# Transposed attention weights in a PSUM bank of their own; q, k and the output projection's halves in turn through one bank; the q/k norm on GpSimd

**Profile.** One profiled execution on the slowest core, in us unless ns is written; L12 is line 12 of the kernel. 1 busy time (PEld: TensorE's weight loads), 2 busy tenths in 40 slices (PEclk: granted clock), 3 DMA queues, 4 the chain that ended last, 5 costly groups with the idle time before them and its releaser, 6 DMA issues.

```text
span 2380.7 us, 38426 instructions; the slowest of 8 cores (2366.1 to 2380.7 us)
## 1 busy us (share of the span) xinstructions
PE 2121.9 (89%) x12720; PEld 1003.4 (42%) x12720; DVE 1192.3 (50%) x1690; ACT 947.8 (40%) x1625; POOL 764.9 (32%) x601
## 2 busy tenths in 40 slices
PE   4999999999996778879999999967878799999998
PEld 2443223233233455554444444434555444444443
DVE  3414777777766777874221112147778742211236
ACT  2413776666753565553210111045555532101121
POOL 1000134445555455542510310124444325103111
PEclk9999999999997999989999999979889899999999
DMA  9604301110124300013860345200000139503449
GB/s 214 175 1 101 68 1 36 36 36 36 37 68 127 100 13 15 12 40 67 139 105 1 59 75 101 47 25 15 12 14 14 40 65 146 98 1 62 80 139 308
DMA packets 53403, 162.32 MB, mean 68 GB/s; under 512 B 6016, under 2 KB 6784, under 8 KB 52704
## 3 DMA queue, kind: packets, MB, share of 16 engines
q0 software_dynamic: 30560, 90.19, 21.4%
q1 hardware_dynamic: 20352, 61.29, 7.9%
q10 hardware_dynamic: 2304, 8.39, 0.9%
HBM read 199.70 MB, written 25.17 MB: 94 GB/s over the span
## 4 chain that ended last, share of the span: by engine, by line
PE 75%; DVE 10%; issue 7%; DMA 5%; ACT 3%; DVEq 0%; POOL 0%; ACTq 0%; SPq 0%; POOLq 0%
PE psum L1615 25%; PE psum L1635 10%; PE psum L572 9%; PE psum L903 6%; PE psum L559 5%; PE psum L464 5%; PE psum L962 3%; PE psum L361 2%; PE psum L579 2%; PE psum L1047 2%; PE psum L1005 2%; DVE wst L629 2%; DMA sf<-scr_s 2%; DVE nm L1118 1%; DMA w<-wv_a 1%
## 5 line engine op out<-in xcount | busy, mean ns | idle before, releaser
L1615 PE MATMUL psum<-h2T,w1b 128*128 128x512 bf16 x2752 | 596.6, 379 | 3.7 <-DVE z L1754 3.1
L1615 PEld LDWEIGHTS psum<-h2T,w1b 128*128 128x128 bf16 x2752 | 268.5, 98 | 327.0 <-issue 5.6
L629 DVE TENSOR_SCALAR wst<-psum 128x1024 bf16<-128x1024 f32 x256 | 310.9, 1223 | 96.2 <-PE psum L559 96.1
L1687 ACT ACTIVATE gel<-psum,b1g 128x512 f32<-128x512 f32 (+1 forms) x176 | 111.3, 683 | 608.9 <-PE psum L1615 608.8
L692 ACT ACTIVATE wst<-psum 128x1024 bf16<-128x1024 f32 x256 | 258.2, 1021 | 142.9 <-PE psum L559 142.9
L1237 ACT ACTIVATE attn<-psum,nm 128x640 bf16<-128x640 f32 (+4 forms) x256 | 185.9, 726 | 247.3 <-DVE nm L1118 244.0
L572 PE MATMUL psum<-wst,va 128*128 128x512 bf16 x1024 | 269.0, 382 | 12.0 <-DVE us L636 8.5
L1741 DVE SCALAR_TENSOR_TENSOR h4a<-psum,b1a,gel 128x512 bf16<-128x512 f32 x136 | 96.0, 747 | 362.2 <-ACT gel L1687 361.8
L1635 PE MATMUL psum<-w2b,h4a 128*128 128x512 bf16 x1088 | 240.3, 380 | 0.0
L1005 PE MATMUL psum<-kz,qr 128*128 128x128 bf16 (+1 forms) x752 | 161.2, 263 | 78.6 <-DVE atT L1111 78.1
L1491 POOL DMA_DIRECT2D w1b<-w_f x88 | 48.5, 552 | 535.3 <-PE psum L1615 530.6
(11 more groups left out here) (119 smaller groups left out, 2722.2 us busy)
## 6 DMA issues: line engine op xcount, KB each, us to landing
w1b<-w_f POOLq DMA_DIRECT2D x84, 512.0 KB, 5.4
w2b<-w_f POOLq DMA_DIRECT2D x22, 512.0 KB, 9.3
xr<-x SPq DMA_DIRECT2D x16, 512.0 KB, 6.9
scr_xn<-xr ACTq DMA_DIRECT2D x16, 512.0 KB, 5.4
yx<-scr_xn SPq DMA_DIRECT2D x16, 512.0 KB, 3.4
scr_s<-yx SPq DMA_DIRECT2D x16, 512.0 KB, 2.6
z<-scr_xn SPq DMA_DIRECT2D x16, 512.0 KB, 7.5
xf<-x POOLq DMA_DIRECT2D x16, 512.0 KB, 7.1
```

Source lines behind the costliest of these rows:

```text
L629: e.tensor_scalar(ws[:, i % 4, :], bank(k, 2 * (ring_item(i) % 3), 2), 0.0, None, ALU.max).then_inc(s["ev_dve"], 1)
L1615: ins = e.matmul(pair[:, nch * 512:(nch + 1) * 512], w[:, kk, ag * 128:(ag + 1) * 128], h2T[:, kk, half * 1024 + nch * 512:half * 1024 + ( ...
```

**Starting point.**

| what | value |
|---|---|
| time, three runs | 2384.46, 2466.98 and 2710.21 us |
| time of the profiled execution | 2382.22 us |
| its span on the slowest core (core 3) | 2380.7 us (2366.1 to 2380.7 over the cores) |
| TensorE busy, whole span | 2121.9 us (89%) |
| VectorE, ScalarE, GpSimd busy | 1192.3 us (50%), 947.8 us (40%), 764.9 us (32%) |
| chain that ended last, by engine | PE 75%, DVE 10%, issue 7%, DMA 5%, ACT 3% |
| PE waits for DVE and ACT, 1620 to 1860 us | 29.9 us for the copy of the transposed weights, 13.2 us for the exponential |

**Task.**

```python
xn = _layernorm(x)                                    # x: (8, 2048, 1024), one row of 8 per core
s  = _L0_attn_ref(xn, ...)                            # 16 heads, relu(q k) / sum, out projection, layer norm
f  = _L0_ffn_ref(xn, ...)                             # DEPTH = 2 of the layer below
x  = x + s * silu(f)

def _layer(x, wqkv, qs, ksc, wo, lg, lb, w1, b1, w2, b2):   # 8 heads of 64
    q, k, v = split(shift_token(x) @ wqkv)
    q, k = rotary_xpos(l2norm(q) * qs, l2norm(k) * ksc)
    o = local_attention(q, k, v)                      # causal, window 512, softmax
    x = x + o @ wo
    h = layernorm(shift_token(x)) * lg + lb
    a, g = split(h @ w1 + b1)
    return x + (a * gelu(g)) @ w2 + b2
```

**Change tried.** Bank 1 now holds the transposed weights of one unit, and no longer half of q and k. q and k go one after the other through bank 0: ScalarE squares each half and copies it to SBUF, and GpSimd multiplies the copy by the norm (VectorE did this from PSUM before). The output projection's halves go through bank 0 as well, one after the other, and the residual sum is split in two. The scores of a unit are now written in one go, ahead of the transposes of the unit two before it, and VectorE takes the maximum ahead of the copy. The cut diff:

```diff
-def out_bank(k, t):
-    return bank(k, 0 if t < NT - 1 else 2, 2)
-def turned(k, u):
-    return bank(k, score_bank(u), 2).bitcast(BF16)[:, 1280:1920]
+def out_bank(t, part):
+    return 0 if t < NT - 1 else 2 + part
+def turned(k):
+    return bank(k, 1).bitcast(BF16)[:, 0:640]
...
     def qk(t, j, part):
-        if j == 0 and part == 0:
...
+        if part == 0:
+            if j:
+                e.wait_ge(s["qc_set"], 2 * (T0 + t) + 1)
+            else:
+                e.wait_ge(s["zt_ev"], T0 + t + 1)
+                if t >= 1:
+                    e.wait_ge(s["qc_set"], 2 * (T0 + t))
+                elif l == 0:
+                    e.wait_ge(s["y_ev"], 14)
+                if t >= 4:
+                    e.wait_ge(s["d_set"], 2 * (T0 + t - 3))
+        ins = project(t, j, bank(k, 0), part)
...
     def out_project(t, part):
...
+        elif t < NT - 1:
+            e.wait_ge(s["d_set"], 2 * (T0 + t) + 1)
         for g in range(4):
-            ins = e.matmul(out_bank(k, t)[:, part * 512:(part + 1) * 512], oT[:, g, :],
-                           wo[:, g, part * 512:(part + 1) * 512], start=(g == 0), stop=(g == 3))
-        if part:
-            ins.then_inc(s["wo_mm"], 1)
+            ins = e.matmul(bank(k, out_bank(t, part)), oT[:, g, :], wo[:, g, part * 512:(part + 1) * 512],
+                           start=(g == 0), stop=(g == 3))
+        ins.then_inc(s["wo_mm"], 1)
...
-    def own_scores(u):
-        if span(u // 8) == 5:
-            if u >= 2:
-                e.wait_ge(s["e_set"], U0 + u - 1)
-            keys(u, 4, 1, False)
-            mask(u, 4, 1).then_inc(s["s5_mm"], 1)
     def weight_turn(u):
         e.wait_ge(s["x_set"], U0 + u + 1)
-        if u >= 2:
-            e.wait_ge(s["e_set"], U0 + u - 1)
+        if u >= 1:
+            e.wait_ge(s["e_set"], U0 + u)
...
             if is_tile(a):
+                if u + 2 < 128:
+                    e.wait_ge(s["x_set"], U0 + u + 1)
+                    scores(u + 2)
                 weight_turn(u)
-                if u + 2 < 128:
-                    scores(u + 2)
             if is_tile(a) and u >= 1:
                 weigh(u - 1)
             side(a, f"{h}A")
-            if is_tile(a) and u + 2 < 128:
-                own_scores(u + 2)
             side(a, f"{h}B")
...
 def t_vector(e, k, l, own, y_stats, y_finish):
...
-    def qk_norm(t):
-        e.wait_ge(s["rn_set"], T0 + t + 1)
-        if t >= 1:
-            e.wait_ge(s["tok_set"], T0 + t)
-        e.tensor_tensor(qk..., wide..., ss[:, 1, :]..., ALU.mult).then_inc(s["qk_set"], 1)
-    def residual(t):
-        e.wait_ge(s["wo_mm"], T0 + t + 1)
-        e.tensor_tensor(zt[:, t, :], zt[:, t, :], out_bank(k, t), ALU.add).then_inc(s["d_set"], 1)
+    def residual(t, part):
+        e.wait_ge(s["wo_mm"], 2 * (T0 + t) + part + 1)
+        half = zt[:, t, part * 512:(part + 1) * 512]
+        e.tensor_tensor(half, half, bank(k, out_bank(t, part)), ALU.add).then_inc(s["d_set"], 1)
...
             if is_tile(a):
+                if u + 2 < 128:
+                    top(u + 2)
                 evict(u)
             if h == 0:
                 if is_tile(a - 2):
-                    residual(a - 2)
+                    residual(a - 2, 1)
...
-            elif h == 5 and is_tile(a + 2):
-                qk_norm(a + 2)
-            elif h == 6 and is_tile(a + 2):
-                sines(a + 2)
+            elif h == 7:
+                if is_tile(a + 2):
+                    sines(a + 2)
+                if is_tile(a - 1):
+                    residual(a - 1, 0)
...
-            if is_tile(a) and u + 2 < 128:
-                top(u + 2)
...
 def t_scalar(e, k, l, own, y_rstd):
-    def square(t):
-        e.wait_ge(s["qk_mm"], 2 * (T0 + t + 1))
+    def move_out(t, j):
+        e.wait_ge(s["qk_mm"], 2 * (T0 + t) + j + 1)
         if t >= 1:
             e.wait_ge(s["tok_set"], T0 + t)
-        e.activation(sq, bank(k, 0, 2), AF.Square).then_inc(s["sq_set"], 1)
+        half = slice(j * 512, (j + 1) * 512)
+        e.activation(sq[:, half], bank(k, 0), AF.Square).then_inc(s["sq_set"], 1)
+        e.activation(qk[:, half], bank(k, 0), AF.Copy).then_inc(s["qc_set"], 1)
...
             elif h == 2:
+                if is_tile(a + 2):
+                    move_out(a + 2, 0)
...
             elif h == 3 and is_tile(a + 2):
-                square(a + 2)
+                move_out(a + 2, 1)
...
 def t_gpsimd(e, k, l):
+    def qk_norm(t):
+        e.wait_ge(s["rn_set"], T0 + t + 1)
+        e.wait_ge(s["qc_set"], 2 * (T0 + t + 1))
+        q3 = qk.rearrange("p (h d) -> p h d", h=16)
+        e.tensor_tensor(q3, q3, three(b["ss"], 2)[:, 1, :]..., ALU.mult).then_inc(s["qk_set"], 1)
...
         if is_tile(a + 2):
+            qk_norm(a + 2)
             rotate(a + 2)
```

More of the change, by code:

```diff
@@ L176 @@
     "zT_zero", "kz_zero", "sh_zero", "zb_set", "zt_mm", "zt_ev", "qk_mm", "v_mm", "v_ev", "sq_set", "ss_set",
-    "rn_set", "qk_set", "t2_set", "c_set", "tok_set", "qt_mm", "qt_ev",
-    "s_mm", "s5_mm", "m_set", "x_set", "t_mm", "e_set", "av_mm2", "on_set", "ot_mm", "ot_ev", "wo_mm", "d_set",
+    "rn_set", "qc_set", "qk_set", "t2_set", "c_set", "tok_set", "qt_mm", "qt_ev",
+    "s_mm", "m_set", "x_set", "t_mm", "e_set", "av_mm2", "on_set", "ot_mm", "ot_ev", "wo_mm", "d_set",
     "sh_in0", "sh_in1", "l_var", "l_rstd", "l_norm", "l_mul", "l_set", "ht_mm", "ht_ev",
@@ L885, in t_tensor @@
     masks = three(b["masks"], 2)
-    wide = bank(k, 0, 2)
     turn = three(bank(k, 2).bitcast(BF16), KT)
@@ L918, in qk @@
     def qk(t, j, part):
-        if j == 0 and part == 0:
-            e.wait_ge(s["zt_ev"], T0 + t + 1)
-            if t >= 1:
[L922 to L928, removed]
+        if part == 0:
[10 more added lines that the diff above has]
+        ins = project(t, j, bank(k, 0), part)
         if part:
@@ L957, in out_project @@
             if t + 3 < NT:
-                e.wait_ge(s["qk_set"], T0 + t + 4)
+                e.wait_ge(s["qc_set"], 2 * (T0 + t + 4))
             else:
-                e.wait_ge(s["d_set"], T0 + t)
+                e.wait_ge(s["d_set"], 2 * (T0 + t))
+        elif t < NT - 1:
+            e.wait_ge(s["d_set"], 2 * (T0 + t) + 1)
         for g in range(4):
-            ins = e.matmul(out_bank(k, t)[:, part * 512:(part + 1) * 512], oT[:, g, :],
-                           wo[:, g, part * 512:(part + 1) * 512], start=(g == 0), stop=(g == 3))
-        if part:
-            ins.then_inc(s["wo_mm"], 1)
+            ins = e.matmul(bank(k, out_bank(t, part)), oT[:, g, :], wo[:, g, part * 512:(part + 1) * 512],
+                           start=(g == 0), stop=(g == 3))
+        ins.then_inc(s["wo_mm"], 1)
     def h_turn(t):
@@ L975, in h_turn @@
         else:
-            e.wait_ge(s["d_set"], T0 + NT)
+            e.wait_ge(s["d_set"], 2 * (T0 + NT))
             e.wait_ge(s["ht_ev"], T0 + t)
@@ L1019, in scores @@
             e.wait_ge(s["x_set"], U0 + u - 1)
+        first = 0
         if n == 5:
@@ L1022, in scores @@
             mask(u, 0, 0)
-            first, last = 1, 4
-        else:
+            first = 1
+        if n < 5:
             keys(u, n - 1, 1, False)
             ins = mask(u, n - 1, 1)
-            first, last = 0, n - 1
-        while first < last:
-            m = min(last - first, 6 - (a - n + 1 + first) % 6)
+        while first < n - 1:
+            m = min(n - 1 - first, 6 - (a - n + 1 + first) % 6)
             ins = keys(u, first, m, True)
             first += m
+        if n == 5:
+            keys(u, 4, 1, False)
+            ins = mask(u, 4, 1)
         ins.then_inc(s["s_mm"], 1)
-    def own_scores(u):
-        if span(u // 8) == 5:
-            if u >= 2:
-                e.wait_ge(s["e_set"], U0 + u - 1)
-            keys(u, 4, 1, False)
-            mask(u, 4, 1).then_inc(s["s5_mm"], 1)
     def weight_turn(u):
         e.wait_ge(s["x_set"], U0 + u + 1)
-        if u >= 2:
-            e.wait_ge(s["e_set"], U0 + u - 1)
+        if u >= 1:
+            e.wait_ge(s["e_set"], U0 + u)
         for j in range(span(u // 8)):
-            ins = e.transpose(turned(k, u)[:, tile_rows(j)], attn[:, u % 3, tile_rows(j)], ident)
+            ins = e.transpose(turned(k)[:, tile_rows(j)], attn[:, u % 3, tile_rows(j)], ident)
         ins.then_inc(s["t_mm"], 1)
@@ L1110, in evict @@
             e.wait_ge(s["av_mm2"], U0 + u - 1)
-        e.tensor_copy(atT[:, u % 2, 0:w], turned(k, u)[:, 0:w]).then_inc(s["e_set"], 1)
+        e.tensor_copy(atT[:, u % 2, 0:w], turned(k)[:, 0:w]).then_inc(s["e_set"], 1)
     def top(u):
@@ L1115, in top @@
         e.wait_ge(s["s_mm"], U0 + u + 1)
-        if span(u // 8) == 5:
-            e.wait_ge(s["s5_mm"], 96 * l + u - 31)
         e.tensor_reduce(nm[:, u % 4:u % 4 + 1], bank(k, score_bank(u), 2)[:, 0:w], axis=AX.X, op=ALU.max,
@@ L1150, in squares @@
     def squares(t):
-        e.wait_ge(s["sq_set"], T0 + t + 1)
+        e.wait_ge(s["sq_set"], 2 * (T0 + t + 1))
```

(39 more changed lines are left out.)

**Estimate beforehand.** TensorE was taken as fullest, about 80% busy, VectorE 78%. Gains 2.7 + 0.6 + 0.4 less 1.6 gave 2.1 us a tile, times 32 tiles 67 us: from 2384 to 2317 us, stated as 2320, range 2265 to 2385 us.

**Effect.** New time over old: 1.0217, so slower.

The changed kernel took 2432.9, 2433.2, 2434.9 and 2437.2 us, against 2381.4 and 2384.5 us before: slower by a ratio of 1.0217, 95% interval 1.0192 to 1.0241.

A forecast was written before the change was run, and what follows sets the result against it.

The forecast's parts named there:

- The scores' wait for the copy goes: TensorE, fifth key tile's scores: waiting for the copy of the transposed weights, 29.9 of 240 us, disappears, 2.7 us a tile.
- The new wait for the first half's sum costs 1.6 us a tile: Output projection: second half waits for VectorE's first-half residual, last in unit 7 behind four sine products; 1.6 us a tile.
- 2.7 us of freed wait, 0.6 us of exponentials and 0.4 us of clock: 3.7 us a tile gained: TensorE's gains per tile: scores' wait gone 2.7 us, half the exponential wait 0.6 us, higher clock 0.4 us.
- The clock should rise a little: TensorE's granted clock, 0.87 to 0.91, rises with fewer stops; estimated gain 0.4 us a tile.
- ScalarE's copies and GpSimd's norm fit into idle time: ScalarE's extra copies, about 1.2 us a tile, and GpSimd's norm, about 2.4 us, fit into idle time.
- The strongest way to the other side is the rotation holding up the next tile's copy: Single q/k buffers: rotation delays ScalarE's next copy, ahead of exponentials; tile 2 us longer, 2450 us; slower by over 2%: 0.13.

**Why the prediction was wrong.**

The main cause of the slowdown is one new wait. The output projection's halves go through one PSUM bank, so the second half can start only when VectorE has added the first half to z, and that sum stood last in VectorE's unit 7 (a unit is one head's attention, eight to a tile), behind the copy of the transposed weights (0.48 us) and the four sine products (1.42 us). In the changed kernel TensorE waits for it in every tile, 25.5 us in 240 us. With this sum alone moved to the end of unit 6 the kernel took 2355.4 us instead of 2433, and with it moved ahead of the sine products 2356 us: two different ways of shortening the same wait, each worth 77 to 78 us. So without it the change would have been a gain of 1.2%. Part of the loss came through the clock: in the steady part of the streams the change made tiles with no stretch at half clock 0.5 us longer (21.66 instead of 21.13 us), and the mean tile 1.4 us (23.43 instead of 22.05 us, over all cores).

Point by point:

- **"The scores' wait for the copy goes."** Right: 29.9 us in 240 us before, none after.
- **"The new wait for the first half's sum costs 1.6 us a tile."** The wait was seen, and its size was too small. I counted little more than the sine products; the chain is copy, sines, sum and then the matmuls, and the trace shows waits of 2.54 us in tile after tile. What the move of the sum gave back is 78 us over 32 tiles, 2.4 us a tile; in tiles at the full clock it gave 2.1 us. By the 2.4 us this is 0.8 us a tile, 26 us in all, of the error.
- **"2.7 us of freed wait, 0.6 us of exponentials and 0.4 us of clock: 3.7 us a tile gained."** This is the step that failed worst. With the new wait out of the way the kernel was only 27 to 30 us faster than before: the stretches with attention got 42 us shorter (1.3 us a tile), and the first steps of the two streams 11.6 us longer. The freed wait had turned mostly into another: TensorE stood for exponentials 8.4 us in 200 us before (1660 to 1860 us), and 26.1 us with the sum moved to unit 6 (1630 to 1830 us). I had let that wait shrink by half; it about tripled. Within a tile at the full clock the exchange can be seen. From unit 4's transposes to unit 5's, and from there to unit 6's, TensorE took 2.38 and 2.65 us before, with waits of 0.8 and 1.5 us in them (0.3 and 1.1 us for the copy, 0.5 us each for an exponential). With the sum moved to unit 6 it took 2.42 and 2.56 us, with waits of 1.0 and 1.6 us, all for exponentials. Only behind unit 6's transposes did the freed wait bring time (6.3 us to the end of the tile before, 4.2 us then), and unit 1 grew by 0.7 us, where TensorE now waits for VectorE's product that finishes the attention. So of the 3.3 us a tile that I counted without the clock, 1.5 us came (21.13 to 19.59 us at the full clock). Why the exponentials end as late as they do is shown only in part: with one of them taken ahead of the copy of k as well, the first of the two stretches fell from 2.42 to 2.00 us, but the second rose from 2.56 to 2.66 us.
- **"The clock should rise a little."** Not to speak of in the changed kernel (0.91 in its steady stretch, 0.89 before), and its half-clock stretches cost more: 1.8 us a tile (23.43 less 21.66 us), against 0.9 us before (22.05 less 21.13 us). So this term, put at a gain of 0.4 us a tile, was a loss of 0.9 us. What the clock gives back has no fixed rate to the pause. With the sum ahead of the sine products half of the pause was left, the clock rose to 0.98, and of the 3.2 us a tile that came back 1.5 us were the wait and 1.6 us TensorE's own work, done at the higher clock. With the sum in unit 6 the whole pause was gone and the clock rose to 0.94 only. And it was 0.94 too with that pause left as it was and one exponential taken ahead of the copy of k.
- **"ScalarE's copies and GpSimd's norm fit into idle time."** Right for the norm in the steady tiles: in the changed kernel GpSimd's rotation behind it ended 2.4 us or more before ScalarE squared the next q, and the norm took 1.9 us. (With the norm back on VectorE the kernel took 2435 to 2439 us, no different, but there the norm took 2.06 us, so this run does not show it.) Roughly right for ScalarE: with one exponential taken ahead of the copy of k the kernel took 2422 us, 11 us less, and 2352 instead of 2355 us once the sum was in unit 6. Wrong for the first three steps of each stream, where no attention hides the chain through the q/k buffers: there the changed kernel lost 5.9 and 6.5 us, 12 of the 50 us, of which putting the norm back on VectorE took away 2.2 and 3.1 us. The rest may be the turns of q and k through one bank; no run separates it. I had allowed 3 us.
- **"The strongest way to the other side is the rotation holding up the next tile's copy."** In the changed kernel it did not: in its steady stretch ScalarE's squares wait for TensorE's matmuls (18.3 us in 240 us) and never for the rotation. The direction was lost on a term that I had in the sum as a small cost.

Taken together, 2433 minus the 2317 of the sum (forecast as 2320) is 116 us: 26 us from the wait, 90 us from a gain that was 118 us on paper and some 28 us in fact, net of the longer first steps. The reading of 21.8 us a tile, from a count of 11 norms in 240 us, was a little low: by the starts of its tiles it was 22.9 us in the steady part of that stream; this moves the terms by about 0.1 us.

**What to carry to other kernels.**

When two things are to pass through one buffer in turn, look at what stands in the queue ahead of the operation that frees it: place that operation directly behind its input, not where there seems to be room; here the place in VectorE's program was worth 3.2% of the whole time. A freed wait can be worth little where another wait stands close behind it, as in the middle of a tile here, so list the waits that would end second before taking credit. And compare tiles at the full clock apart from the mean of all tiles: here 1.3 us of the wait and 1.6 us of the clock came back with one and the same edit, and with another edit 2.1 and about 1 us.

**What the runs showed of the hardware.**

TensorE's clock changed between its two levels within a tile. The second half of the output projection (four 128x512 matmuls) in two successive tiles of the changed kernel, from its timeline (start us, us, engine, line, operation; in brackets the idle time before and what ended it):

```profile
1758.79 1.02 PE L967 MATMUL psum<-wo,oT 128*128 128x512 bf16 x4 [2.54 <-DVE z L1166]
1782.11 1.86 PE L967 MATMUL psum<-wo,oT 128*128 128x512 bf16 x4 [2.54 <-DVE z L1166]
```

The same wait and the same four matmuls: once at the full level of 2.4 GHz, once 1.8 times as long, in a stretch (1781.6 to 1785.0 us) that the trace has at half clock, 1.2 GHz. In both tiles TensorE had also idled 1.6 us for an exponential one unit earlier. The Trainium skill, "TensorE: Matmul & The Clock Gate", section "HAM oscillation — how this bites in real kernels", describes a kernel whose TensorE goes back to half clock at each wait for an operand that a DMA brings and begins each group of matmuls slow. The traces here agree in part: 0.91 granted with pauses of 2.5 us in each tile, 0.98 with 1.2 us. But it was 0.94 with the 2.5 us left and one exponential earlier, 0.94 with that pause gone, and 0.89 in the kernel before, where TensorE's waits for VectorE and ScalarE in the steady stretch were 1.8 us at most. So the pause in unit 7 alone does not set the clock, and the runs do not show what does.

A product on VectorE got slower when its operand moved from PSUM to SBUF and GpSimd ran beside it. The q/k norm took 1.225 us in each of 32 tiles before, reading q and k from PSUM, also in the few tiles where it overlapped with a sum on GpSimd (by 0.3 us on every core, once by 0.92 us on core 6). With the norm back on VectorE and both operands in SBUF it took 1.224 us where GpSimd was idle, and 2.06 us in most tiles, where it began while GpSimd was in the midst of the layer norm's last sum. From the timeline of the run with norm and sum both early:

```profile
1708.30 1.28 POOL L1354 TENSOR_TENSOR h2b<-sh,lb 128x512 bf16<-128x512 f32 x1
1708.59 2.07 DVE L1157 TENSOR_TENSOR qk<-qk,ss 128x1024 f32<-128x1024 f32 x1 [0.30 <-ACT ss L1270]
```

GpSimd's sum ends at 1709.58; from there to VectorE's end at 1710.66 are 1.08 us, close to the 1.22 us that the product takes alone, as if it had mostly stood until GpSimd was done. The Trainium skill, "SBUF — State Buffer", section "Who interferes with whom", states that a VectorE instruction with two SBUF inputs contends with a GpSimd instruction that reads SBUF, and that the order of issue decides which of the two is blocked. These traces agree: 0.84 us more, and only in the tiles in which the two overlap by more than 0.2 us. So the norm on GpSimd, reading ScalarE's copy, did not merely move 1.2 us off VectorE; put back in that form, from the copy in SBUF, it costs VectorE about 2.0 us in the steady tiles.
